# Elementwise work of a decoder layer moved from GpSimd to VectorE, with operands in PSUM

## The chip, the core and the metric

The kernel runs on one core of a Trainium2 chip. The metric is the time of one execution on the device, in microseconds, as the median of several executions. "TensorE", "VectorE", "ScalarE", "GpSimd" and "SyncE" are PE, DVE, ACT, POOL and SP in the profile.

## The reference

One decoder layer in float32 on 8 sequences of 256 tokens, width 512: retention attention with a GELU feed-forward network, a WKV recurrence over the context, and a mixture of experts with one shared expert. What matters here:

```python
x = x + attn(layernorm(x))          # retention, then x + gelu(h @ fc1 + b1) @ fc2 + b2
x = x + wkv(decay, first, layernorm(x), ctx)   # a, b: running sums over the 256 tokens
h = layernorm(x)
# experts: top 4 of 16 by sigmoid(h @ gate_w) + bias, weights renormalized
routed = sum_e combine[:, e] * (silu(h @ wg[e].T) * (h @ wu[e].T)) @ wd[e].T
shared = (silu(h @ sg.T) * (h @ su.T)) @ sd.T
x = x + routed + shared
```

## The kernel before, in words

The program has three parts. The first is attention (not touched). The second, `ffn_wkv_phase`, holds the feed-forward network, the WKV recurrence, the router and the shared expert. The third, `moe_phase`, builds the lists of tokens per expert and runs 47 units of routed experts.

Every float32 product on TensorE is made of three passes over "halves": a value is split into a rounded first half and the rest (value minus first half). ScalarE makes first halves, another engine the rest. This holds for weights, for the columns of x (`cols_halves`), and for hidden activations (`hidden_halves`).

**The middle loop.** The feed-forward network goes over 4 blocks of 512 tokens with 8 slices of weights each, 32 steps in all. Four steps make one turn (a "quarter", `m` = 0 to 7), and each turn also carries one batch of WKV, two turns behind: `slot(m, s)` with s = 0 to 3 on each engine. TensorE's slot is `first` (24 matmuls of 512 columns into `k_g_ps`), a few transposes, and `down` (24 matmuls into `k_d_ps`). TensorE's `first` of the next slot waits for `hidden_rest` (VectorE, L1452), the rest-half of the hidden activation, `k_hidden_halves<-k_g_ps`. VectorE's queue is in order: in slot 1 `keys` (L1309, L1311), `hidden_rest`, `values` (L1319); in slot 2 `routed` (L1397 to L1428, 16 small operations on 128x32 that pick the top four experts), `hidden_rest`, `sums` (L1325 to L1330); in slot 3 `hidden_rest`, `shares` (a reciprocal of 128x1024, L1336) and `quotient` (L1342).

GpSimd makes the rest-halves of the weights in each slot (`w1_rest` L950, `w2_rest` L955, 128x1024 each), and besides: `scales` (L961, L963, small), in slot 2 `xs_rest` (L974, the rest-half of the x columns of the batch before) and in slot 3 `x_add` (L969, the accumulator `acc` plus the layer's input x). ScalarE's slot 1 ends with `x_columns` (L1136, transposed x from PSUM `turns_ps` into `xT`), `logit_exps` (L1149, behind TensorE's router matmuls L1620) and `xs_first` (L1144, first half of the x columns, read from `xT`). SyncE loads the next weights as soon as GpSimd's rest of the old ones is done.

**The tail.** After the loop the last two batches `p` = 6 and `q` = 7 of WKV remain, and the shared expert in 8 groups g of 256 tokens. Their order is written out by hand on each engine. A group is: TensorE `s_first(g, 0)` and `s_first(g, 1)` (L1655, gate and up, 24 matmuls of 256 columns each), ScalarE `s_gated` (silu into `s_gate`, L1158) and `s_up_out` (copy of up into `s_up`, L1162), GpSimd `s_product` (L999), ScalarE `s_first_half` (L1170), GpSimd `s_rest` (L1003), TensorE `s_down(g)` (L1670, 12 matmuls of 512 columns), ScalarE `s_out` (two copies from PSUM, L1180) and GpSimd `s_add` (L1010, two additions into `acc`). In the tail GpSimd also makes `other_values`, `key_sum` and `value_sum` (L980, L984, L989) for p and q. `ranks()` (L1680) on TensorE waits for the routing of q; behind it `places()` (L2144 to L2188) and eight `hots` (four operations each, L2098 to L2105) on VectorE build the lists, and TensorE's list matmuls (L2281) come behind the last `s_down`.

## Time and profile before

| | |
|---|---|
| median of 3 runs | 1551.53 us (1546.08 to 1552.32) |
| the profiled execution | 1555.46 us, its span 1553.7 us |
| granted TensorE clock, mean over the span | 0.943 |
| busy: TensorE, VectorE, ScalarE, GpSimd | 1356.9, 959.4, 654.6, 816.0 us |
| chain that ended last | TensorE 36% of the span, VectorE 18%, issue 7%, DMA 7%, GpSimd 3%, ScalarE 2% |
| attention | to about 410 us |
| middle loop of the second part | about 425 to 864 us |
| tail of the second part and lists | about 868 to 1034 us |
| routed experts | to the end |

The rows quoted below come from one profiled execution. A row of a timeline gives the start in us from the span's beginning, the duration of the row, the engine, the line in the program, the operation, output<-inputs, partitions x elements, and how many instructions the row holds; brackets at its end give the idle time before it and what ended it.

### The profile page before, as it was taken

The page shows a single profiled execution, that of the slowest core. Times are in us where ns is not written, and L with a number is a line of the kernel's source. Part 1 is how long each engine was busy: PE and PEld are TensorE (multiplying, and loading weights), DVE is VectorE, ACT ScalarE, POOL GpSimd, SP SyncE. Part 2 cuts the span into 40 slices and gives each one's busy share as a digit, 9 for nine tenths or more (in the row PEclk, how much of TensorE's full clock was granted, in tenths as well). Part 3 has the DMA queues.
Part 4 walks back from the last instruction along what each step waited for, and adds up shares of the span by engine and source line. Part 5 has one row for each costly group of instructions (what it writes and reads, how often), then busy time and mean ns, then how long its engine had stood idle before and what let it go on. Part 6 is the DMA issues. An engine that isn't in the chain of part 4 may idle for free.

```text
span 1553.7 us, 23110 instructions
## 1 busy us (share of the span) xinstructions
PE 1356.9 (87%) x8176; PEld 1174.0 (76%) x8176; DVE 959.4 (62%) x1381; ACT 654.6 (42%) x1010; POOL 816.0 (53%) x582
## 2 busy tenths in 40 slices
PE   5999999997499999889889847759999989999994
PEld 4888888886368878678677746749988888888883
DVE  5454444443336568888788998666655566565562
ACT  4222222122246446356346413216556556655652
POOL 1323333321435544455355454527888888888883
PEclk9999999999579999999999877989999999999997
DMA  5000000000123232233223102126687786776765
GB/s 220 15 15 13 13 13 0 13 0 1 49 95 113 101 109 97 95 122 109 95 103 101 41 6 76 55 85 161 123 197 189 154 208 135 160 152 151 153 137 74
DMA packets 57016, 145.57 MB, mean 94 GB/s; under 512 B 14370, under 2 KB 14626, under 8 KB 53780
## 3 DMA queue, kind: packets, MB, share of 16 engines
q0 software_dynamic: 34592, 80.59, 23.5%
q1 hardware_dynamic: 22372, 64.30, 11.9%
q8 instruction: 32, 0.52, 0.1%
q14 instruction: 20, 0.16, 0.0%
HBM read 154.46 MB, written 33.03 MB: 121 GB/s over the span
## 4 chain that ended last, share of the span: by engine, by line
PE 36%; DVE 18%; issue 7%; DMA 7%; POOL 3%; ACT 2%; POOLq 0%; DVEq 0%; ACTq 0%
PE m_g_ps L2252 10%; PE k_g_ps L1578 8%; PE k_d_ps L1590 7%; DMA out<-m_y_rows_sb,m_y_at_sb 6%; PE m_d_ps L2265 4%; DVE k_bb_sb L1311 3%; DVE k_rank_sb L1414 2%; PE turns_ps L2238 2%; PE turns_ps L1600 1%; PE k_d_ps L1670 1%; DVE k_aa_sb L1319 1%; DVE m_w_halves_sb L2032 1%; POOL m_x_rows_sb L1917 1%; PE k_g_ps L1655 1%; POOL out L1950 1%
## 5 line engine op out<-in xcount | busy, mean ns | idle before, releaser
L2252 PE MATMUL m_g_ps<-m_xT_halves_sb,m_w_halves_sb 128*128 128x256 f32 x2256 | 287.0, 288 | 28.9 <-issue 18.8
L2252 PEld LDWEIGHTS m_g_ps<-m_xT_halves_sb,m_w_halves_sb 128*128 128x128 f32 x2256 | 278.3, 195 | 36.8 <-issue 36.3
L1578 PE MATMUL k_g_ps<-k_cols_halves_sb,k_w_halves_sb 128*128 128x512 f32 x768 | 194.3, 411 | 22.0 <-DVE k_hidden_halves_sb L1452 20.6
L1950 POOL DMA_INDIRECT out<-m_y_rows_sb,m_y_at_sb x94 | 181.8, 1934 | 45.7 <-issue 28.0
L1590 PE MATMUL k_d_ps<-k_w_halves_sb,k_hidden_halves_sb 128*128 128x512 f32 x768 | 191.4, 404 | 4.9 <-DVE k_hidden_halves_sb L1452 4.9
L1578 PEld LDWEIGHTS k_g_ps<-k_cols_halves_sb,k_w_halves_sb 128*128 128x128 f32 x768 | 152.0, 200 | 57.8 <-issue 23.4
L1590 PEld LDWEIGHTS k_d_ps<-k_w_halves_sb,k_hidden_halves_sb 128*128 128x128 f32 x768 | 146.1, 194 | 38.4 <-DVE k_hidden_halves_sb L1452 5.3
L950 POOL TENSOR_TENSOR k_w_halves_sb<-k_w_raw_sb,k_w_halves_sb 128x1024 fp32r<-128x1024 f32 x34 | 82.9, 2437 | 126.3 <-ACT k_w_halves_sb L1078 126.2
L531 PE MATMUL proj_ps<-attn_w_halves_sb,hT_halves_sb 128*128 128x512 f32 x576 | 143.2, 403 | 1.6 <-DVE hT_halves_sb L371 1.6
L1917 POOL DMA_INDIRECT m_x_rows_sb<-xn_rows,m_x_at_sb x94 | 104.8, 1114 | 64.4 <-DVE m_x_at_sb L2075 30.4
L2265 PE MATMUL m_d_ps<-m_w_halves_sb,m_hidden_halves_sb 128*128 128x512 f32 x564 | 136.8, 391 | 0.0
L1907 POOL DMA_INDIRECT m_w_raw_sb<-moe_w,m_w_at_sb x94 | 115.6, 1230 | 28.6 <-issue 26.2
L531 PEld LDWEIGHTS proj_ps<-attn_w_halves_sb,hT_halves_sb 128*128 128x128 f32 x576 | 108.0, 191 | 28.2 <-DVE attn_w_halves_sb L471 1.7
L219 POOL TENSOR_TENSOR qk_rows_sb<-rot_cos_sb,rot_sin_sb 128x512 f32<-128x512 f32 x32 | 40.9, 1278 | 166.7 <-DVE rot_sin_sb L385 166.7
L2265 PEld LDWEIGHTS m_d_ps<-m_w_halves_sb,m_hidden_halves_sb 128*128 128x128 f32 x564 | 103.0, 188 | 19.5
L1995 ACT ACTIVATE m_hidden_halves_sb<-m_hidden_sb 128x512 fp32r<-128x512 f32 x47 | 29.7, 632 | 200.6 <-DVE m_hidden_sb L2053 200.6
L2032 DVE TENSOR_TENSOR m_w_halves_sb<-m_w_raw_sb,m_w_halves_sb 128x2048 fp32r<-128x2048 f32 x47 | 108.5, 2308 | 7.5 <-ACT m_w_halves_sb L1969 7.5
L2082 DVE TENSOR_SCALAR m_y_at_sb<-m_list_sb 128x2 int32 (+1 forms) x47 | 9.2, 196 | 150.0 <-DMA out<-m_y_rows_sb,m_y_at_sb 150.0
L955 POOL TENSOR_TENSOR k_w_halves_sb<-k_w_raw_sb,k_w_halves_sb 128x1024 fp32r<-128x1024 f32 x33 | 83.7, 2536 | 28.9 <-ACT k_w_halves_sb L1084 28.9
L1969 ACT ACTIVATE m_w_halves_sb<-m_w_raw_sb 128x2048 fp32r<-128x2048 f32 x47 | 90.6, 1927 | 6.7 <-DMA m_w_raw_sb<-moe_w,m_w_at_sb 6.6
L224 POOL TENSOR_TENSOR norm_small_sb<-norm_small_sb,minus_half_sb 128x32 f32<-128x32 f32 x8 | 43.5, 5439 | 87.1 <-DVE norm_small_sb L418 87.1
L1090 ACT ACTIVATE k_g_ps<-k_g_ps,k_fc_b_sb 128x512 f32<-128x512 f32 x64 | 42.3, 661 | 87.6 <-PE k_g_ps L1578 87.5
(267 smaller groups left out, 2544.7 us busy)
## 6 DMA issues: line engine op xcount, KB each, us to landing
k_w_raw_sb<-ffn_w SPq DMA_DIRECT2D x64, 512.0 KB, 3.6
xin_sb<-x SPq DMA_DIRECT2D x8, 512.0 KB, 3.4
k_x_sb<-x SPq DMA_DIRECT2D x8, 512.0 KB, 4.2
k_vT_sb<-ctx SPq DMA_DIRECT2D x8, 512.0 KB, 3.4
xn_rows<-k_xn_rows_of_batch_sb SPq DMA_DIRECT2D x8, 512.0 KB, 3.0
out<-acc SPq DMA_DIRECT2D x16, 256.0 KB, 2.0
scores_masked_sb_sb<-attn_w SPq DMA_DIRECT2D x3, 1024.0 KB, 7.4
qk_rows_sb<-attn_w SPq DMA_DIRECT2D x2, 1024.0 KB, 7.4
```

The costliest lines, as they stand in the source:

```text
L531: last = pe.matmul(bank, hT[:, i, st, k, :], whl[:, j, w, k, :], start=(n == 0 and k == 0), stop=(n == 2 and k == KC - 1))
L950: pool.tensor_tensor(w1h[:, par, 1, :], raw1[:, :], w1h[:, par, 0, :].bitcast(F32), ALU.subtract).then_inc(w1_lo, 1)
L955: pool.tensor_tensor(w2h[:, par, 1, :], raw2[:, :], w2h[:, par, 0, :].bitcast(F32), ALU.subtract).then_inc(w2_lo, 1)
L1578: last = pe.matmul(gps[:, c, :], w1(par, x, k, c), cols[:, y, k, bass.ds(j * TB, TB)], start=(m == 0 and k == 0), stop=(m == 2 and k == KC ...
L1590: last = pe.matmul(dps[:, t, :], hh[:, par, x, c, t * P:(t + 1) * P], w2(par, y, c), start=(e == 0 and m == 0 and c == 0), stop=(e == FS - ...
L1907: pool.indirect_dma_start(buf[:, par, :], None, src, bass.IndirectOffsetOnAxis(w_at[:, at, :], 0), bounds_check=(NE + 1) * P - 1, oob_is_e ...
L1917: pool.indirect_dma_start(xr[:, g.par, h, :], None, xn, bass.IndirectOffsetOnAxis(x_at[:, g.par, h:h + 1], 0))\
L1950: pool.indirect_dma_start(out, bass.IndirectOffsetOnAxis(y_at[:, g.par, h:h + 1], 0), y[:, g.par, h, :], None, compute_op=ALU.add)\
L1969: act.activation(w1h[:, g.par, 0, :], raw1[:, g.par, :], ACT.Copy).then_inc(w1_hi, 1)
L2032: dve.tensor_tensor(w1h[:, g.par, 1, :], raw1[:, g.par, :], w1h[:, g.par, 0, :].bitcast(F32), ALU.subtract).then_inc(w1_lo, 1)
L2252: last = pe.matmul(gps[:, g.par, part, c, :], w1h[:, g.par, i, w:w + P], xh[:, g.par, j, k, :], start=(m == 0 and k == 0), stop=(m == 2 an ...
L2265: last = pe.matmul(dps[:, h, :], hh[:, g.par, i, c, h * P:(h + 1) * P], w2h[:, g.par, j, c * D:(c + 1) * D], start=(m == 0 and c == 0), st ...
```

## The change

GpSimd keeps the rest-halves of the weights, `scales` and `value_sum`. Everything else it did between elementwise tensors goes to VectorE:

- `x_add`: two additions of 128x512 in VectorE's slot 2, behind `routed` and ahead of `hidden_rest` (it was one of 128x1024 in GpSimd's slot 3).
- `xs_rest`: two operations of 128x512 that read the transposed x from PSUM; ScalarE's first halves of the x columns also come from PSUM, in `x_columns`, ahead of the router. TensorE's router (`logits`) overwrites that PSUM bank, so it now waits for the first of the two `xs_rest` operations.
- `s_product` reads the up part from PSUM and writes the product there, in place (`s_hid` is now `gps[:, 1, :]`); `s_rest` reads it there; `s_up_out` is gone. TensorE's next `s_first(g, 1)` waits for `s_rest` instead.
- `s_add` adds from PSUM (`k_d_ps`) into `acc`; `s_out` is gone, and TensorE's next `s_down` waits for `s_added`.
- `other_values` and `key_sum` of p and q: VectorE (`key_sums`).
- The hand-written orders of the tail are new on VectorE, ScalarE and TensorE, and the products, rests and additions of groups 4 to 7 are put between the operations of `places` and `hots`.

```diff
-            def x_add(b):
-                pool.wait_ge(x_loaded, 16 * (b + 1))
-                pool.wait_ge(c_rows_made, ST * (b + 1))
-                two = acc[:, bass.ds(ST * b, ST), :]
-                pool.tensor_tensor(two, two, xin[:, :, :], ALU.add).then_inc(x_added, 1)
...
+            def x_add(b):
+                dve.wait_ge(x_loaded, 16 * (b + 1))
+                for st in range(ST):
+                    last = dve.tensor_tensor(rows(b, st), rows(b, st), xin[:, st, :], ALU.add)
+                last.then_inc(x_added, 1)
+            def xs_rest(b):
+                ps = late if known(b) and b == B - 1 else xps
+                for st in range(ST):
+                    dve.wait_ge(xs_hi, ST * b + st + 1)
+                    dve.tensor_tensor(x_cols(1, b, st), turned_cols(ps, st), x_cols(0, b, st).bitcast(F32),
+                                      ALU.subtract).then_inc(xs_lo, 1)
...
+        def s_product(dve, g):
+            dve.wait_ge(s_gate_made, g + 1)
+            dve.wait_ge(s_first_up, 2 * g + 2)
+            dve.tensor_tensor(s_hid, s_gate, s_hid, ALU.mult).then_inc(s_hid_made, 1)
+        def s_rest(dve, g):
+            dve.wait_ge(s_hid_hi, g + 1)
+            dve.tensor_tensor(hh[:, g % 2, 1, :, 0:S], s_hid.rearrange("p (c t) -> p c t", c=IC),
+                              hh[:, g % 2, 0, :, 0:S].bitcast(F32), ALU.subtract).then_inc(s_hid_lo, 1)
+        def s_add(dve, g):
+            for st in range(ST):
+                dve.wait_ge(s_down_up, ST * g + st + 1)
+                dve.tensor_tensor(rows(g, st), dps[:, st, :], rows(g, st), ALU.add).then_inc(s_added, 1)
+        s_gate = raw1[:, 0:IC * S]
+        s_hid = gps[:, 1, :]
...
             def logits(b):
                 pe.wait_ge(xT_copied, ST * b + ST)
-                ps = late if last_one else xps
+                if last_one:
+                    pe.wait_ge(logits_exp, b)
+                else:
+                    pe.wait_ge(xs_lo, ST * b + 1)
...
             value_sum(p)
-            xs_rest(p - 1, xT[:, :, :, :])
-            s_product(1)
-            s_add(0)
...
             value_sum(q)
-            s_product(2)
             scales(p, 1, ln2_stats, ln2_step)
...
             quotient(p)
+            s_rest(dve, 1)
             keys(q)
+            y_rows(p)
             values(q)
-            y_rows(p)
             y_stats(p)
+            s_add(dve, 1)
+            s_product(dve, 2)
+            key_sums(q)
+            ln_rows(p, 1, ln2_step, rows2_made)
             shares(q)
-            ln_rows(p, 1, ln2_step, rows2_made)
+            s_rest(dve, 2)
+            xs_rest(p)
             quotient(q)
+            s_add(dve, 2)
+            s_product(dve, 3)
...
             for q in range(HOTS):
                 hots(q)
+                if q == 0:
+                    done.s_add(dve, 6)
+                    done.s_product(dve, 7)
+                if q == 1:
+                    done.s_rest(dve, 7)
+                if q == 2:
+                    done.s_add(dve, 7)
```

The order of VectorE's instructions around two places of slots 1 and 2 of a turn, before (`k_ev`, `k_bb`, `k_aa` are the WKV products and sums):

```order
L1309 TENSOR_TENSOR k_ev_sb<-k_ek_sb,k_vT_sb 128x1024
L1311 SCALAR_TENSOR_TENSOR k_bb_sb<-k_keep_sb,k_ek_sb 128x256 x4
L1452 TENSOR_TENSOR k_hidden_halves_sb<-k_g_ps,k_hidden_halves_sb 128x512 x2
L1319 SCALAR_TENSOR_TENSOR k_aa_sb<-k_keep_sb,k_ev_sb 128x256 x4
L1397 TENSOR_SCALAR k_score_sb<-k_score_sb 128x32
```

and now, in the program changed (its line numbers are its own; L1384 is `xs_rest`):

```order
L1222 TENSOR_TENSOR k_ev_sb<-k_ek_sb,k_vT_sb 128x1024
L1224 SCALAR_TENSOR_TENSOR k_bb_sb<-k_keep_sb,k_ek_sb 128x256 x4
L1370 TENSOR_TENSOR k_hidden_halves_sb<-k_g_ps,k_hidden_halves_sb 128x512 x2
L1384 TENSOR_TENSOR k_cols_halves_sb<-turns_ps,k_cols_halves_sb 128x4x128 x2
L1232 SCALAR_TENSOR_TENSOR k_aa_sb<-k_keep_sb,k_ev_sb 128x256 x4
L1315 TENSOR_SCALAR k_score_sb<-k_score_sb 128x32
```

The split of the x columns stands behind the hidden rest and ahead of the value scans. Further on, at the end of `routed`, before:

```order
L1424 TENSOR_REDUCE k_total_sb<-k_chosen_sb 128x2
L1426 RECIPROCAL k_total_sb<-k_total_sb 128x2
L1428 TENSOR_TENSOR expert_weights<-k_chosen_sb,k_total_sb 128x2x16
L1452 TENSOR_TENSOR k_hidden_halves_sb<-k_g_ps,k_hidden_halves_sb 128x512 x2
L1325 TENSOR_TENSOR k_ev_sb<-k_ek_sb,k_vT_sb 128x1024
```

and now (L1376 is `x_add`):

```order
L1344 RECIPROCAL k_total_sb<-k_total_sb 128x2
L1346 TENSOR_TENSOR expert_weights<-k_chosen_sb,k_total_sb 128x2x16
L1376 TENSOR_TENSOR acc<-acc,k_x_sb 128x512 x2
L1370 TENSOR_TENSOR k_hidden_halves_sb<-k_g_ps,k_hidden_halves_sb 128x512 x2
L1239 TENSOR_TENSOR k_ev_sb<-k_ek_sb,k_vT_sb 128x1024
```

The two additions stand between the last routing operation and the hidden rest. The tail on VectorE behind the last `ln_rows(q, 0)`, before:

```order
L1309 TENSOR_TENSOR k_ev_sb<-k_ek_sb,k_vT_sb 128x1024
L1311 SCALAR_TENSOR_TENSOR k_bb_sb<-k_keep_sb,k_ek_sb 128x256 x4
L1319 SCALAR_TENSOR_TENSOR k_aa_sb<-k_keep_sb,k_ev_sb 128x256 x4
L1397 TENSOR_SCALAR k_score_sb<-k_score_sb 128x32
L1399 RECIPROCAL k_score_sb<-k_score_sb 128x32
L1401 TENSOR_TENSOR k_biased_sb<-k_score_sb,k_expert_bias_sb 128x32
```

and now (L839, L843 and L849 are `s_product`, `s_rest` and `s_add`, L1239 and L1241 `key_sums`, L1254 the reciprocal of `shares`):

```order
L839 TENSOR_TENSOR k_g_ps<-k_w_raw_sb,k_g_ps 128x512
L1222 TENSOR_TENSOR k_ev_sb<-k_ek_sb,k_vT_sb 128x1024
L1224 SCALAR_TENSOR_TENSOR k_bb_sb<-k_keep_sb,k_ek_sb 128x256 x4
L1384 TENSOR_TENSOR k_cols_halves_sb<-turns_ps,k_cols_halves_sb 128x4x128 x2
L1232 SCALAR_TENSOR_TENSOR k_aa_sb<-k_keep_sb,k_ev_sb 128x256 x4
L843 TENSOR_TENSOR k_hidden_halves_sb<-k_g_ps,k_hidden_halves_sb 128x2x256
L1239 TENSOR_TENSOR k_ev_sb<-k_ek_sb,k_vT_sb 128x1024
L1241 TENSOR_TENSOR k_ek_sb<-k_ek_sb,k_bb_sb 128x1024
L849 TENSOR_TENSOR acc<-k_d_ps,acc 128x512 x2
L1254 RECIPROCAL k_ek_sb<-k_ek_sb 128x1024
L1315 TENSOR_SCALAR k_score_sb<-k_score_sb 128x32
```

The product, rest and additions of group 0, the column split and the key sums have come in, and routing (L1315) moved behind the reciprocal.

## Rows read from the trace of the kernel before

**Rows 1.** The page: engines' busy time; the group of line 1090.

```profile
PE 1356.9 (87%) x8176; PEld 1174.0 (76%) x8176; DVE 959.4 (62%) x1381; ACT 654.6 (42%) x1010; POOL 816.0 (53%) x582
...
L1090 ACT ACTIVATE k_g_ps<-k_g_ps,k_fc_b_sb 128x512 f32<-128x512 f32 x64 | 42.3, 661 | 87.6 <-PE k_g_ps L1578 87.5
```

**Rows 2.** Windows, tail: length, busy (count) of PE, PEld, DVE, ACT, POOL; PEclk, DMA, GB/s.

```profile
868.00:956.00 88.00, 58.28 (x366) 54.98 (x367) 79.93 (x111) 31.32 (x53) 46.21 (x33) 0.77 0.11 42
```

**Rows 3.** Timeline of VectorE, a turn of the middle loop: start, duration, engine, line.

```profile
725.10 1.26 DVE L1452 TENSOR_TENSOR k_hidden_halves_sb<-k_g_ps,k_hidden_halves_sb 128x512 fp32r<-128x512 f32 x2
726.28 2.42 DVE L1319 TENSOR_TENSOR_SCAN k_aa_sb<-k_keep_sb,k_ev_sb 128x256 f32<-128x256 f32 x4
...
730.15 4.52 DVE L1414 TENSOR_TENSOR_SCAN k_rank_sb<-k_ones_sb,k_nover_sb,k_ties_sb 128x16 f32<-128x16 f32 x2
734.71 2.32 DVE L1417 SCALAR_TENSOR_TENSOR k_chosen_sb<-k_rank_sb,k_ties_sb 128x32 f32<-128x32 f32 x1
...
740.14 2.18 DVE L1428 TENSOR_TENSOR expert_weights<-k_chosen_sb,k_total_sb 128x32 f32<-128x32 f32 x1
742.23 1.27 DVE L1452 TENSOR_TENSOR k_hidden_halves_sb<-k_g_ps,k_hidden_halves_sb 128x512 fp32r<-128x512 f32 x2
```

**Rows 4.** Timeline of GpSimd (POOL), the same turn.

```profile
729.86 2.41 POOL L950 TENSOR_TENSOR k_w_halves_sb<-k_w_raw_sb,k_w_halves_sb 128x1024 fp32r<-128x1024 f32 x1 [6.40 <-ACT k_w_halves_sb L1078]
732.23 2.40 POOL L955 TENSOR_TENSOR k_w_halves_sb<-k_w_raw_sb,k_w_halves_sb 128x1024 fp32r<-128x1024 f32 x1
734.58 2.40 POOL L974 TENSOR_TENSOR k_cols_halves_sb<-k_xT_sb,k_cols_halves_sb 128x1024 f32 x1
737.00 2.38 POOL L950 TENSOR_TENSOR k_w_halves_sb<-k_w_raw_sb,k_w_halves_sb 128x1024 fp32r<-128x1024 f32 x1
739.92 2.34 POOL L955 TENSOR_TENSOR k_w_halves_sb<-k_w_raw_sb,k_w_halves_sb 128x1024 fp32r<-128x1024 f32 x1 [0.54 <-ACT k_w_halves_sb L1084]
742.22 2.36 POOL L969 TENSOR_TENSOR acc<-acc,k_x_sb 128x1024 f32 x1
```

**Rows 5.** Timeline of VectorE in the tail: the rank scans beside an idle GpSimd.

```profile
941.20 0.40 DVE L1414 TENSOR_TENSOR_SCAN k_rank_sb<-k_ones_sb,k_nover_sb,k_ties_sb 128x16 f32<-128x16 f32 x2
```

**Rows 6.** Timeline of TensorE (PE), the turn of rows 3.

```profile
725.80 1.85 PE L1620 MATMUL turns_ps<-k_gate_w_sb,k_xT_sb 128*128 128x16 f32 x16
...
733.09 5.60 PE L1590 MATMUL k_d_ps<-k_w_halves_sb,k_hidden_halves_sb 128*128 128x512 f32 x24
743.05 7.89 PE L1578 MATMUL k_g_ps<-k_cols_halves_sb,k_w_halves_sb 128*128 128x512 f32 x24 [4.36 <-DVE k_hidden_halves_sb L1452]
```

**Rows 7.** Windows: the matmuls behind the stall of rows 6; columns as in rows 2.

```profile
743.05:751.00 7.95, 7.95 (x25) 6.37 (x26) 5.57 (x5) 1.26 (x2) 1.53 (x1) 0.71 0.51 182
```

**Rows 8.** Timeline of VectorE, routed experts: both inputs in SBUF, 128x512.

```profile
1058.28 0.69 DVE L2058 TENSOR_TENSOR m_hidden_halves_sb<-m_hidden_sb,m_hidden_halves_sb 128x512 fp32r<-128x512 f32 x1 [0.70 <-ACT m_hidden_halves_sb L1995]
```

**Rows 9.** Timeline of VectorE in the tail: its start, the last normalization, the last routing.

```profile
867.00 1.23 DVE L1342 TENSOR_TENSOR k_ek_sb<-k_ev_sb,k_ek_sb 128x1024 f32<-128x1024 f32 x1
...
937.64 1.00 DVE L1288 TENSOR_SCALAR k_xn_rows_of_batch_sb<-acc,k_mean_var_sb,k_rstd_sb 128x512 f32<-128x512 f32 x2 [1.10 <-POOL k_rstd_sb L963]
...
953.80 1.08 DVE L1428 TENSOR_TENSOR expert_weights<-k_chosen_sb,k_total_sb 128x32 f32<-128x32 f32 x1
```

**Rows 10.** Timeline of TensorE, second layers of the shared expert, tail.

```profile
968.26 3.06 PE L1670 MATMUL k_d_ps<-k_w_halves_sb,k_hidden_halves_sb 128*128 128x512 f32 x12 [1.59 <-POOL k_hidden_halves_sb L1003]
...
998.76 5.28 PE L1670 MATMUL k_d_ps<-k_w_halves_sb,k_hidden_halves_sb 128*128 128x512 f32 x12 [4.08 <-POOL k_hidden_halves_sb L1003]
```

**Rows 11.** Groups of VectorE, 868 to 956 us: xcount, busy us, mean ns.

```profile
L1319 DVE TENSOR_TENSOR_SCAN k_aa_sb<-k_keep_sb,k_ev_sb 128x256 f32<-128x256 f32 x8 | 8.7, 1151 | 0.0
L1311 DVE TENSOR_TENSOR_SCAN k_bb_sb<-k_keep_sb,k_ek_sb 128x256 f32<-128x256 f32 x4 | 6.7, 1724 | 0.0
...
L1408 DVE TENSOR_TENSOR k_over_sb<-k_biased_sb,k_top_sb 128x32 f32<-128x32 f32 x3 | 4.5, 1489 | 0.1
```

**Rows 12.** Timeline of VectorE: building the lists goes on.

```profile
1006.62 0.94 DVE L2098 TENSOR_TENSOR m_row_hot_sb<-m_place_row_starts_sb,k_routing_consts_sb 128x752 f32<-128x752 f32 x1 [11.20 <-PE turns_ps L2281]
```

More of the change, by code:

```diff
@@ L1131, in x_columns @@
                     act.wait_ge(logits_up, b)
-                    act.wait_ge(xs_lo, b)
+                ps = late if last else xps
                 for st in range(ST):
@@ L1493, in slot @@
                 elif w and s == 1:
+                    if before:
+                        xs_rest(b - 1)
                     values(b)
```

165 lines of the change are left out of this document (51 added, 114 removed).

## The prediction

> **What bounds the kernel now.** The page comes first: TensorE is busy 87% of the span, VectorE 62%, GpSimd 53% [rows 1]. Such averages hide who waits, so the stretches come next. Between 868 and 956 us VectorE is busy 79.93 of 88 us and TensorE 58.28 [rows 2]: this stretch (the last two batches of the WKV part, with the first shared-expert groups between them) runs at VectorE's pace.
>
> The timeline of one turn of the middle loop shows why VectorE is slow. Two scans of 16 elements take 4.52 us and a 32-element operation (L1417) 2.32 [rows 3]; in the tail, with GpSimd idle, the same two scans take 0.40 [rows 5]. Laid beside GpSimd [rows 4], each long one ends when a GpSimd operation ends: the scans at 734.67 against 734.63, L1417 at 737.03 against 736.98, L1428 at 742.32 against 742.26. L1452, which reads one operand from PSUM, takes its usual 1.27 for two beside L969 on GpSimd. So in this kernel a VectorE operation with both inputs in SBUF and a GpSimd tensor_tensor exclude each other for a whole instruction, and between back-to-back GpSimd operations VectorE gets through one at a time; with a PSUM input it runs freely. That is what everything below rests on.
>
> Who pays is seen on TensorE [rows 6]: its second layer ends at 738.7, the next first layer starts at 743.05, 4.36 us later, released by L1452, which stood behind the routing operations. The 24 matmuls then take 7.89 instead of 5.60: the granted clock in 743.05 to 751 is 0.71 [rows 7], part of it at the lower level, after an idle engine. Five turns have this stall, 4.36 to 4.87 us each; in the last one VectorE, not TensorE, ends latest anyway.
>
> **The middle loop, per turn.** Off GpSimd go L974 and L969, 2.39 and 2.36 us [rows 4]. VectorE gets two splits from PSUM, 1.27 for both by L1452, which has the same shape and operands [rows 3], and two x additions of 128x512 with both inputs in SBUF, 0.69 each with nothing in the way [rows 8]. ScalarE reads PSUM four times instead of twice, but ahead of the router matmuls, where it used to sit waiting for them, and copies no 128x1024 tile behind them.
>
> Moved waits, on the clock of rows 3 to 6. The hidden split ends at 726.3, as before. The two new splits end at 727.55. TensorE's router matmuls now wait for the first of them, 727.0 instead of 725.80: 1.2 us lost, and the first layer behind them moves to 728.7. The value scans, 2.42, end at 729.9. GpSimd's next operation follows ScalarE's weight copy, which follows the router: it starts at 730.2, not 729.86. The routing chain starts at 729.9, so its third operation (L1401) waits for GpSimd until 732.6 and its fifth (L1408) until 735.0. Then L974 is no longer behind: GpSimd starts again only when the next weights have landed, as it did at 737.00, now about 737.35. Between 735.0 and there the rest of routing fits, about 2.2 us, and it ends at 737.2 instead of 742.3. The first x addition runs to 737.9. GpSimd, waiting since 737.35, goes ahead and the second addition ends at 740.9. L1452 follows: its first half is out at 741.5. TensorE ended its second layer at 739.8, so it stalls 1.7 us instead of 4.36. Pauses of 1.59 us left the clock up in this trace, one of 4.08 did not [rows 10], so the 2.3 to 2.5 us of slow matmuls should go too.
>
> Gain per turn: start of the first layer 743.05 to 741.55, 1.5 us, and 2.45 of clock: 3.95. Four turns: 15.8. In the fifth, VectorE's sums decide; their first instruction now meets GpSimd's last weight split, so the tail's start, the end of L1342 at 868.2 [rows 9], moves by only 0.9. The bounds of a turn: nothing gained, if routing meets one more GpSimd operation and both additions another; and 5.7, if TensorE doesn't stall at all.
>
> **The tail.** Removed from VectorE's stretch is blocked time. The four L1311 scans take 6.7 us where four unblocked take 2.42, and the eight L1319 ones 8.7 where they would take 4.8; L1408 takes 4.5 for three where 0.6 would do [rows 3, 11]. These are 12 us; L1311's other four and six further routing groups of the same view hold some 14 more: 26. GpSimd keeps only two value sums and the small scales there. Added to VectorE are four products and four splits (0.68 each, one PSUM operand), eight PSUM additions (0.68), six column splits (0.68) and the four 128x1024 operations of the key sums (1.2 each): 19.7 us. The net of 6 us is small against the reordering, so I followed the new order piece by piece. The first chain, that of the sixth batch, gets through 7 us earlier. The second loses this again: VectorE waits for the first layers of shared group 2 before its product (1.6 us), and the second normalization of the sixth batch now stands behind GpSimd's second value sum, whose keys come late (3.3 us idle); the sixth batch's transposes are then late for ScalarE's half of group 2. The last normalization starts at 942.7, 5 us later than at 937.64; but with four groups' elementwise work done the routing of the last batch, its small operations unblocked, ends at 952.5 instead of 954.9 [rows 9], and TensorE has group 3's second layer behind it already, where before it still had it ahead.
>
> From there on five groups go through TensorE, 8.8 us each at full rate; before, each had a pause of 1.2 to 1.7 us for GpSimd's L1003 and the last one 4.08 with a slow second layer of 5.28 [rows 10]. Now VectorE interleaves products and splits with building the lists. It is late for two splits (1.7 and 1.4 us) and badly for the last, which stands behind a whole one-hot group of 3.85 us: TensorE waits 5 us and runs its last second layer slowly, as before. It ends at 997.1 instead of 1004.0, and the list building of [rows 12] restarts at 999.8 instead of 1006.62. One pair of additions (1.27) now stands in that VectorE-paced stretch. Tail: 6.8 - 1.3 = 5.5 us, the 0.9 included. Its bounds: -6 (VectorE late for every group by as much as for the last) to +14 (no group pauses and the last split in time).
>
> At the price of a PSUM operand row and rule differ. L1452 with a PSUM operand takes 1.27 for two, L2058 with SBUF only 0.69 for one [rows 3, 8]: no surcharge, and none in the sum. The products also write PSUM in place, which no VectorE row shows; the nearest is ScalarE's L1090, in place in PSUM, 0.66 for 512 columns [rows 1]. I take 0.68; 0.8 as the upper bound would be 1 us over eight. The Trainium skill, VectorE: DVE Perf Modes, section on the TRN2 errata, gives VectorE a fixed 58 cycles for SBUF sources and 120 for PSUM ones. By that (an estimate) the 48 operations moved to PSUM operands would add 3 us; this trace does not show it.
>
> Outside these stretches attention and the routed experts keep their instructions, and I cost them at nothing. The stores of the result, which the first scatter of the experts waits for, can end a few us later; the cover is the list building and the first unit's whole work, tens of us, and if it were gone the first scatter would wait those few us. **Sum:** 15.8 + 5.5 = 21.3 us off the profiled execution, 1555.5 to 1534.2 us. The median shown, 1551.53, lies 3.9 lower; with the same gain it gives 1530.
>
> **Rivals.**
> 1. The added work eats the gain in the loop. For: 1.27 + 1.38 us of it stand exactly in front of the late L1452, and TensorE pays 1.2 for the router; if one more GpSimd operation of 2.4 us comes between, a turn gains 0 to 1. Against: the exclusion costs routing over 8 us per turn now, and 2 of the 6 GpSimd operations beside it go [rows 4]. Time: 1551.5 - 3 - 5.5, about 1543 to 1547.
> 2. No stall left. If both additions slip in before GpSimd's restart, L1452 is out at 739 and the turn gains 5.7: 22.8 + 5.5, and 3 more in the last turn, since its sums then start 3 us earlier: 1520. Against: in the walk above 0.15 us separates routing's end from GpSimd's restart, and the second addition needs 1.3; possible, not likely. The rule in the Trainium skill, SBUF — State Buffer, section on who interferes with whom, that the first to start holds the pair for the whole instruction, makes this a matter of which comes first.
> 3. The other side: VectorE is the bound and the long small operations don't shrink, because a VectorE operation of two SBUF inputs is as often held by the weight splits that stay (four of the six [rows 4]). Then each turn is longer by what is added, 2.65 us plus the router's 1.2: 19 us over five turns, and the tail, 19.7 us of additions in a stretch that VectorE fills at 91% [rows 2], longer by 5 to 10. Time: 1577. It decides from the point where less than 2.65 us of blocking per turn goes away. Against: L1417 at 2.32 was held by L974 alone, which goes.
>
> **Chances.** Forecast 0.6 (1522 to 1541), rival 1 0.17, rival 2 0.15, rival 3 0.08. A measurement can tell 0.5%, 7.8 us, from no change. Faster by more: the forecast, rival 2 and a part of rival 1 (0.06), 0.81; within it the rest of rival 1 and a little of rival 3, 0.13; slower 0.06. The range, 1515 to 1547, takes in rival 1 and most of rival 2.
>
> **What would show it.** Right: the router waits about 1.2 us for the new split; L1417, L1420 and L1428 fall to 0.2 us; the stall before the fourth first layer of a turn is 1 to 2 us and its matmuls take 5.6; GpSimd is busy some 90 us less; the last shared second layer waits 4 to 6 us for its split. Wrong: small routing operations still at 2.3 us behind one another, the stall at 4 us or more, or the lists starting no earlier against the tail's start than the 138 us of now.

## The result, and the profile after

The change makes the kernel faster. Its median is 1528.12 us (1526.91 to 1532.67, 4 runs) beside 1548.8 us of the kernel before on the same chip (1538.56 to 1552.32, 4 runs); the ratio is 0.9883, with a 95% interval of 0.9853 to 0.9913, so 13 to 23 us. On another chip it was 0.9879 (after_again, below).

The page after, the engines' busy time, answers to the first of [rows 1]:

```profile
PE 1348.8 (88%) x8176; PEld 1168.5 (77%) x8176; DVE 942.4 (62%) x1449; ACT 640.4 (42%) x994; POOL 724.2 (47%) x530
```

GpSimd lost 91.8 us of busy time (816.0 before). VectorE was given that work and is busy 17 us less than before (959.4): what it lost is time in which its operations were held.

The timeline of VectorE in the turn that answers to [rows 3] (L1384 is the new column split, L1376 the x addition, L1370 the hidden split, which was L1452):

```profile
711.53 1.27 DVE L1384 TENSOR_TENSOR k_cols_halves_sb<-turns_ps,k_cols_halves_sb 128x512 fp32r<-128x512 f32 x2
712.72 2.42 DVE L1232 TENSOR_TENSOR_SCAN k_aa_sb<-k_keep_sb,k_ev_sb 128x256 f32<-128x256 f32 x4
...
715.64 2.35 DVE L1319 TENSOR_TENSOR k_biased_sb<-k_score_sb,k_expert_bias_sb 128x32 f32<-128x32 f32 x1
...
718.31 2.03 DVE L1326 TENSOR_TENSOR k_over_sb<-k_biased_sb,k_top_sb 128x32 f32<-128x32 f32 x1
...
721.26 0.21 DVE L1338 TENSOR_TENSOR expert_mask<-k_over_sb,k_chosen_sb 128x32 f32<-128x32 f32 x1
...
722.17 0.22 DVE L1346 TENSOR_TENSOR expert_weights<-k_chosen_sb,k_total_sb 128x32 f32<-128x32 f32 x1
722.28 3.49 DVE L1376 TENSOR_TENSOR acc<-acc,k_x_sb 128x512 f32<-128x512 f32 x2
725.69 1.28 DVE L1370 TENSOR_TENSOR k_hidden_halves_sb<-k_g_ps,k_hidden_halves_sb 128x512 fp32r<-128x512 f32 x2
```

GpSimd in the same turn, which answers to [rows 4]:

```profile
715.54 2.40 POOL L966 TENSOR_TENSOR k_w_halves_sb<-k_w_raw_sb,k_w_halves_sb 128x1024 fp32r<-128x1024 f32 x1 [6.83 <-ACT k_w_halves_sb L1027]
717.90 2.39 POOL L971 TENSOR_TENSOR k_w_halves_sb<-k_w_raw_sb,k_w_halves_sb 128x1024 fp32r<-128x1024 f32 x1
722.76 2.46 POOL L966 TENSOR_TENSOR k_w_halves_sb<-k_w_raw_sb,k_w_halves_sb 128x1024 fp32r<-128x1024 f32 x1 [2.47 <-ACT k_w_halves_sb L1027]
```

And TensorE, which answers to [rows 6]:

```profile
712.35 1.93 PE L1576 MATMUL turns_ps<-k_gate_w_sb,k_xT_sb 128*128 128x16 f32 x16 [1.14 <-DVE k_cols_halves_sb L1384]
...
719.66 5.60 PE L1543 MATMUL k_d_ps<-k_w_halves_sb,k_hidden_halves_sb 128*128 128x512 f32 x24
726.52 5.69 PE L1531 MATMUL k_g_ps<-k_cols_halves_sb,k_w_halves_sb 128*128 128x512 f32 x24 [1.25 <-DVE k_hidden_halves_sb L1370]
```

The reader sees the forecast turn: two routing operations are held until a GpSimd operation ends (717.99 beside 717.94, 720.34 beside 720.29), the later ones take 0.2, the second x addition is held by GpSimd's restart at 722.76, and the stall is 1.25 us with matmuls at full rate.

Not every turn is like that. The turn above is `m` = 5. In three of the five turns from `m` = 3 on (3, 6 and 7) the pattern is this one, here turn 3, all engines in order of time:

```profile
607.85 1.93 PE L1576 MATMUL turns_ps<-k_gate_w_sb,k_xT_sb 128*128 128x16 f32 x16 [1.13 <-DVE k_cols_halves_sb L1384]
609.63 7.33 PE L1531 MATMUL k_g_ps<-k_cols_halves_sb,k_w_halves_sb 128*128 128x512 f32 x24
...
617.75 1.29 DVE L1376 TENSOR_TENSOR acc<-acc,k_x_sb 128x512 f32<-128x512 f32 x2
...
619.45 2.39 POOL L966 TENSOR_TENSOR k_w_halves_sb<-k_w_raw_sb,k_w_halves_sb 128x1024 fp32r<-128x1024 f32 x1 [3.69 <-ACT k_w_halves_sb L1027]
```

And the window of its 24 matmuls behind the router (length, busy and count of PE, PEld, DVE, ACT, POOL, then the clock, DMA share, GB/s):

```profile
609.60:617.00 7.40, 7.40 (x27) 5.96 (x27) 7.12 (x15) 4.63 (x6) 4.72 (x2) 0.77 0.25 80
```

The clock of TensorE is at its lower level (1.2 GHz instead of 2.4) for part of the matmuls behind the router, 0.77 granted over the window, after 1.13 us of idle and the router's narrow matmuls: 7.33 instead of 5.7. GpSimd's restart comes later with it, 11.6 us behind the router's start instead of 10.4, both x additions get through in 1.29, and there is no stall. In the five profiles that were made of a loop of this order, each of the turns 3 to 6 has slow matmuls (1.6 us, in one turn 2.5 and a slow router besides) or a stall of 1.2 us, never both, and the loop takes 272.9 to 274.0 us in all five.

**Where the 28.7 us between the two profiled executions lie.** From the first layer of turn 3 (578.41 before, 571.19 after) to the tail's start (868.28 and 844.15) the loop takes 289.9 before and 273.0 after: 16.9 us. From there to the experts' first gather 166.9 and 165.5: 1.5. The routed experts differ by 3.1. The other 7.2 lie ahead of turn 3, where they are chance: a second profile of the changed kernel started its turn 3 at 580.20, 9.0 later than the first. So the two stretches that the forecast speaks of gave 18.4 us of the 28.7, and the medians differ by 20.7. Four rows of the tail after, VectorE and TensorE in order of time:

```profile
900.20 1.00 DVE L1201 TENSOR_SCALAR k_xn_rows_of_batch_sb<-acc,k_mean_var_sb,k_rstd_sb 128x512 f32<-128x512 f32 x2 [3.28 <-POOL k_rstd_sb L979]
...
928.47 0.18 DVE L1315 TENSOR_SCALAR k_score_sb<-k_score_sb 128x32 f32<-128x32 f32 x1 [3.82 <-ACT k_score_sb L1091]
...
971.78 4.94 PE L1626 MATMUL k_d_ps<-k_w_halves_sb,k_hidden_halves_sb 128*128 128x512 f32 x12 [5.27 <-DVE k_hidden_halves_sb L843]
...
979.31 0.94 DVE L2055 TENSOR_TENSOR m_row_hot_sb<-m_place_row_starts_sb,k_routing_consts_sb 128x752 f32<-128x752 f32 x1 [7.58 <-PE turns_ps L2252]
```

### The profile page after: what moved, and what is told of

It reads as the page before. It is cut to its first block, busy times and chain, and to the rows that moved or that the text cites. A ratio compares the mean times of both kernels' runs of the same rounds, so it can differ in the third digit from the quotient of the medians.

```text
span 1525.0 us, 23063 instructions
## 1 busy us (share of the span) xinstructions
PE 1348.8 (88%) x8176; PEld 1168.5 (77%) x8176; DVE 942.4 (62%) x1449; ACT 640.4 (42%) x994; POOL 724.2 (47%) x530
## 4 chain that ended last, share of the span: by engine, by line
PE 34%; DVE 16%; issue 9%; DMA 8%; POOL 4%; ACT 1%; POOLq 0%; DVEq 0%; ACTq 0%
PE k_g_ps L1531 9%; PE k_d_ps L1543 8%; PE m_g_ps L2223 7%; DMA out<-m_y_rows_sb,m_y_at_sb 7%; PE m_d_ps L2236 3%; DVE k_bb_sb L1224 3%; PE k_d_ps L1626 2%; POOL m_x_rows_sb L1874 2%; PE k_g_ps L1611 1%; PE turns_ps L1553 1%; PE turns_ps L2209 1%; DVE m_w_halves_sb L1989 1%; DVE m_xT_halves_sb L2001 1%; POOL out L1907 1%; DVE k_ek_sb L1254 1%
## 5 line engine op out<-in xcount | busy, mean ns | idle before, releaser
L1907 POOL DMA_INDIRECT out<-m_y_rows_sb,m_y_at_sb x94 | 186.5, 1984 | 43.7 <-issue 21.9
L1531 PE MATMUL k_g_ps<-k_cols_halves_sb,k_w_halves_sb 128*128 128x512 f32 x768 | 189.7, 405 | 8.0 <-DVE k_hidden_halves_sb L1370 6.5
L1543 PE MATMUL k_d_ps<-k_w_halves_sb,k_hidden_halves_sb 128*128 128x512 f32 x768 | 185.6, 395 | 0.0
L1543 PEld LDWEIGHTS k_d_ps<-k_w_halves_sb,k_hidden_halves_sb 128*128 128x128 f32 x768 | 142.9, 189 | 31.6 <-issue 3.0
L1864 POOL DMA_INDIRECT m_w_raw_sb<-moe_w,m_w_at_sb x94 | 111.2, 1183 | 28.6 <-issue 26.5
L971 POOL TENSOR_TENSOR k_w_halves_sb<-k_w_raw_sb,k_w_halves_sb 128x1024 fp32r<-128x1024 f32 x33 | 84.6, 2564 | 27.0 <-ACT k_w_halves_sb L1033 27.0
L1939 ACT ACTIVATE m_xT_halves_sb<-turns_ps 128x512 fp32r<-128x512 f32 x94 | 50.9, 599 | 47.3 <-PE turns_ps L2209 47.3
```

The lines of the kernel that those rows point to most:

```text
L971: pool.tensor_tensor(w2h[:, par, 1, :], raw2[:, :], w2h[:, par, 0, :].bitcast(F32), ALU.subtract).then_inc(w2_lo, 1)
L1531: last = pe.matmul(gps[:, c, :], w1(par, x, k, c), cols[:, y, k, bass.ds(j * TB, TB)], start=(m == 0 and k == 0), stop=(m == 2 and k == KC ...
L1543: last = pe.matmul(dps[:, t, :], hh[:, par, x, c, t * P:(t + 1) * P], w2(par, y, c), start=(e == 0 and m == 0 and c == 0), stop=(e == FS - ...
L1864: pool.indirect_dma_start(buf[:, par, :], None, src, bass.IndirectOffsetOnAxis(w_at[:, at, :], 0), bounds_check=(NE + 1) * P - 1, oob_is_e ...
L1907: pool.indirect_dma_start(out, bass.IndirectOffsetOnAxis(y_at[:, g.par, h:h + 1], 0), y[:, g.par, h, :], None, compute_op=ALU.add)\
```

## The experiments

Ratios are to the kernel before as it ran on the same chip; the chips differ by some us, so the ratios, not the medians, are compared. Two ratios of 4 to 12 executions each can be told apart from 0.004 to 0.005 on. "Loop" runs from the first layer of turn 3 (by its weights; TensorE makes it in the last slot of turn 2, the third first layer ahead of the router) to the tail's start, "shared" from there to the end of the last shared second layer, both in the one profiled execution.

| kernel | median us | ratio, 95% interval | loop | shared |
|---|---|---|---|---|
| before | 1548.8 | 1 | 289.9 | 135.8 |
| changed | 1528.1 | 0.9883 (0.9853 to 0.9913) | 273.0 | 132.6 |
| after_again | 1530.3 | 0.9879 (0.9846 to 0.9912) | 274.0 | 132.4 |
| loop_only | 1541.1 | 0.9932 (0.9907 to 0.9957) | 272.9 | 135.5 |
| tail_only | 1551.1 | 0.9989 (0.9962 to 1.0017) | 285.5 | 132.7 |
| x_add_back | 1529.7 | 0.9855 (0.9826 to 0.9883) | 267.3 | 132.3 |
| xs_rest_back | 1557.2 | 1.0030 (1.0001 to 1.0060) | 294.3 | 132.4 |
| pool_twice | 1536.8 | 0.9937 (0.9915 to 0.9959) | 279.8 | 132.7 |
| splits_from_sbuf | 1547.0 | 1.0004 (0.9978 to 1.0029) | 289.6 | 133.0 |
| sbuf_but_wait | 1536.0 | 0.9884 (0.9844 to 0.9924) | 272.9 | 132.6 |
| tail_order | 1523.7 | 0.9838 (0.9808 to 0.9867) | 273.0 | 128.8 |
| add_back_tail | 1524.3 | 0.9784 (0.9748 to 0.9820) | 267.4 | 124.2 |
| pool_behind_routing | 1523.7 | 0.9808 (0.9771 to 0.9845) | 267.7 | 127.5 |
| gate_no_wait | 1514.0 | 0.9729 (0.9695 to 0.9763) | 259.8 | 128.6 |

**The changed kernel again.**

> The changed kernel once more, so that the others stand beside it on the same chip. 0.985 to 0.992 of the kernel before. Whether a turn has the 1.2 us stall may differ from the first profile; each turn has the router's wait of 1.13 to 1.16 us.

Three turns had the stall here (1.22 to 1.27), and one the slow matmuls. The last turn had neither and waits 8.42 us at the tail's start instead of 7.34.

**Loop or tail: loop_only and tail_only.**

```diff
 # loop_only: before.py, loop alone changed; the tail's x_columns, xs_first, xs_rest stay
+                    if before:
+                        xs_rest(b - 1)     # vector, slot 1
+                if s == 2:
+                    x_add(m)               # vector, slot 2
 # tail_only: after.py, these calls back on GpSimd in slots 2 and 3
```

> The kernel before with only the loop's part of the change (x additions in slot 2 and column splits in slot 1 on VectorE; everything after the loop, the last three column splits too, as before). Theory A (the gain is made in the loop, where GpSimd's operations held VectorE's small ones): 13 to 17 us off the kernel before, about 1534; the stall before a turn's fourth first layer 0 to 1.3 us instead of 4.4; the router waits 1.1 to 1.2 us per turn. Theory B (the loop gains little, what the profile shows there is the place of the clock's drops, and the gain is the tail's): under 6 us off, above 1543.

> The changed kernel with the loop's part undone (x additions and loop column splits on GpSimd again, the splits from the SBUF copy of x); the tail as changed. Theory A: 0 to 4 us off the kernel before, 1545 to 1549, stalls of 4.4 us before the fourth first layers with slow matmuls as before. Theory B: 10 us or more off. With loop_only the two should add up to what the whole change gives, within 3 us; if they don't, the parts help or hinder each other.

The loop alone gives 0.68%, 10.5 us, between the 13 to 17 of theory A and theory B's under 6; its interval, 6.6 to 14.4 us, reaches into A's range and not into B's. The tail alone gives 0.11%, 1.7 us, not to be told from nothing. Their profiles agree with A: the loop of loop_only takes 272.9, as in the changed kernel, with stalls of 1.22 and 1.21 in two turns and none in three; the shared part of tail_only takes 132.7, as there. Loop and tail together make 0.9921 beside 0.988 of the whole, a difference of 6 us that the intervals just cover, so whether the parts help each other stays open. That the two profiles of one unchanged loop, before's and tail_only's, take 289.9 and 285.5 shows how far one profiled execution can be trusted.

**Which part of the loop: x_add_back and xs_rest_back.** Each is the changed kernel with one function called on GpSimd again (`x_add` in slot 3, or `xs_rest` in slot 2 from `xT`). xs_rest_back changes two more things with it: ScalarE's first half of the x columns is made from `xT` again, behind the router's exponentials, and the router no longer waits for a split.

```diff
+                if s == 3:
+                    x_add(m)               # gpsimd, x_add_back
-                if s == 2:
-                    x_add(m)               # vector
 # xs_rest_back, abbreviated: slots 1 and 2
+                if s == 2 and before:
+                    xs_rest(b - 1)         # gpsimd, reads xT
-                    if before:
-                        xs_rest(b - 1)     # vector, slot 1
+                    xs_first(b - 1)        # scalar, behind logit_exps
-                    pe.wait_ge(xs_lo, ST * b + 1)   # router, in the loop
```

> The changed kernel with the x additions alone back on GpSimd, in slot 3. Theory A: VectorE's split follows routing directly, so no turn has the stall that is left (1.2 us in two of five); in slot 3 GpSimd's 2.4 us stand beside shares and quotient, which nobody but the last turn waits for. Within 3 us of the changed kernel, to either side: 1525 to 1531. If the x additions were what was worth moving: 1535 or more.

> The changed kernel with the loop's column splits alone back on GpSimd in slot 2, read from the SBUF copy. Theory A: GpSimd's L974 stands in slot 2 again, routing ends 2.4 us or more later, and the two x additions now stand behind it: a stall of 4 to 5.5 us in each turn with slow matmuls; the router no longer waits (1.1 us back). 12 to 18 us slower than the changed kernel, 1540 to 1547. If the splits' place did not matter: within 3 us of the changed kernel.

The x additions were not worth moving. With them back on GpSimd no turn has the 1.2 us stall, the wait at the tail's start falls from 7.34 to 4.69 us, and the loop is 5.7 us shorter; the ratio, 0.9855, is 0.003 better than the changed kernel's, a little less than the intervals can tell. With the column splits back the loop's whole gain is gone: the kernel is 0.3% slower than before and some 23 us behind the changed kernel, more than the 12 to 18 expected. How much of that is GpSimd's operation and how much the router's missing wait, splits_from_sbuf tells below. Turn 5 of xs_rest_back, engines in order of time:

```profile
733.87 4.51 DVE L1355 TENSOR_TENSOR_SCAN k_rank_sb<-k_ones_sb,k_nover_sb,k_ties_sb 128x16 f32<-128x16 f32 x2
...
738.29 2.40 POOL L997 TENSOR_TENSOR k_cols_halves_sb<-k_xT_sb,k_cols_halves_sb 128x1024 f32 x1
738.41 2.33 DVE L1358 SCALAR_TENSOR_TENSOR k_chosen_sb<-k_rank_sb,k_ties_sb 128x32 f32<-128x32 f32 x1
...
740.81 2.40 POOL L969 TENSOR_TENSOR k_w_halves_sb<-k_w_raw_sb,k_w_halves_sb 128x1024 fp32r<-128x1024 f32 x1
741.03 2.23 DVE L1363 TENSOR_TENSOR k_chosen_sb<-expert_mask,k_score_sb 128x32 f32<-128x32 f32 x1
...
743.71 2.31 DVE L1369 TENSOR_TENSOR expert_weights<-k_chosen_sb,k_total_sb 128x32 f32<-128x32 f32 x1
745.93 1.28 DVE L1399 TENSOR_TENSOR acc<-acc,k_x_sb 128x512 f32<-128x512 f32 x2
...
747.96 7.25 PE L1552 MATMUL k_g_ps<-k_cols_halves_sb,k_w_halves_sb 128*128 128x512 f32 x24 [5.57 <-DVE k_hidden_halves_sb L1393]
```

One more GpSimd operation (L997) in front of the next weights' L969 and routing is held to 746.0; the stall is 5.57, just above the 4 to 5.5 expected. It is longer than the 4.36 of before by the two x additions, 1.2 us, as they now stand in its path.

**The mechanism by itself: pool_twice.** x_add_back, with one GpSimd operation of slot 2 made twice.

```diff
                 pool.wait_ge(w1_hi, n + 1)
+                if b is not None:          # slot 2, from turn 3 on
+                    pool.tensor_tensor(w1h[:, par, 1, :], raw1[:, :], w1h[:, par, 0, :].bitcast(F32),
+                                       ALU.subtract).then_inc(twice, 1)
+                    pool.wait_ge(twice, b)
                 pool.tensor_tensor(w1h[:, par, 1, :], raw1[:, :], w1h[:, par, 0, :].bitcast(F32),
```

> The kernel x_add_back with GpSimd's first weight split of slot 2 made twice (the same values written again), from turn 3 on: three GpSimd operations in a row beside routing instead of two. Theory A (a VectorE operation with two SBUF inputs and a GpSimd tensor_tensor exclude each other whole): one more of the 128x32 operations of a turn takes 2 us or more (three instead of two), routing ends about 2.4 us later, and a stall of 1 to 3 us comes before the fourth first layer of each turn: 3 to 12 us slower than x_add_back. Theory B (the small operations are slow for a reason of their own): two slow ones per turn as before, no stall, within 2 us of x_add_back.

The groups of rank scans over the five turns (busy us, mean ns), of x_add_back and then of pool_twice:

```profile
L1348 DVE TENSOR_TENSOR_SCAN k_rank_sb<-k_ones_sb,k_nover_sb,k_ties_sb 128x16 f32<-128x16 f32 x10 | 2.0, 240 | 0.2
```

```profile
L1353 DVE TENSOR_TENSOR_SCAN k_rank_sb<-k_ones_sb,k_nover_sb,k_ties_sb 128x16 f32<-128x16 f32 x10 | 11.9, 1224 | 0.2
```

The extra operation adds a third held one to the two of each turn, in four turns a rank scan, as theory A says, and the kernel is slower by 0.8%, 12.7 us. The profiled loop is 12.4 us longer than that of x_add_back, 279.8 (569.17 to 848.92) beside 267.3, which is the whole of it and about one GpSimd operation per turn. The stall did not come where it was expected: none ahead of the fourth first layer, but 1.0 to 2.4 us in three turns ahead of the next transposes, which wait for VectorE's L1281, since the sums behind routing were late (4.6 us in all). The wait at the tail's start is 8.14 instead of 4.69, and TensorE, slow behind the router in four turns instead of three, is busy 261.2 us in the loop instead of 256.9.

**The router's wait: splits_from_sbuf.** The clock loss behind the router was not in the forecast, so its wait was taken away: both halves come from `xT`, and the router needs no split. Two waits of ScalarE, which `xT` as a source needs, come in besides (not shown); the control below has them too.

```diff
-                    act.activation(x_cols(0, b, st), turned_cols(ps, st), ACT.Copy).then_inc(xs_hi, 1)
+                    act.activation(x_cols(0, b, st), xT[:, st, :, :], ACT.Copy).then_inc(xs_hi, 1)
-                    dve.tensor_tensor(x_cols(1, b, st), turned_cols(ps, st), x_cols(0, b, st).bitcast(F32),
+                    dve.tensor_tensor(x_cols(1, b, st), xT[:, st, :, :], x_cols(0, b, st).bitcast(F32),
-                    pe.wait_ge(xs_lo, ST * b + 1)
```

> The changed kernel, with both halves of the loop's x columns made from the SBUF copy of x instead of from PSUM (still on VectorE, in the same place), so that the router need not wait for a split. Theory A (the router's wait of 1.15 us and the clock drop behind it in three of five turns, matmuls at 7.3 instead of 5.7, are the price of reading PSUM): no wait ahead of the router, its matmuls and the next 24 at full rate, 7 to 10 us faster than the changed kernel. VectorE's splits keep 0.69 each with two SBUF inputs, as GpSimd is idle at that time. Theory B (the wait only moves, as VectorE's split then still precedes the value scans): within 2 us of the changed kernel.

Both theories fell: no wait, the 24 matmuls behind the router at 5.75 in every turn, and yet all of the change's gain is gone. The same turn, engines in order of time:

```profile
716.93 4.58 DVE L1236 TENSOR_TENSOR_SCAN k_aa_sb<-k_keep_sb,k_ev_sb 128x256 f32<-128x256 f32 x4
718.37 2.60 POOL L966 TENSOR_TENSOR k_w_halves_sb<-k_w_raw_sb,k_w_halves_sb 128x1024 fp32r<-128x1024 f32 x1 [5.46 <-ACT k_w_halves_sb L1027]
720.93 2.78 POOL L971 TENSOR_TENSOR k_w_halves_sb<-k_w_raw_sb,k_w_halves_sb 128x1024 fp32r<-128x1024 f32 x1
721.44 2.31 DVE L1319 TENSOR_SCALAR k_score_sb<-k_score_sb 128x32 f32<-128x32 f32 x1
...
725.63 2.39 POOL L966 TENSOR_TENSOR k_w_halves_sb<-k_w_raw_sb,k_w_halves_sb 128x1024 fp32r<-128x1024 f32 x1 [1.92 <-ACT k_w_halves_sb L1027]
725.79 2.31 DVE L1342 TENSOR_TENSOR expert_mask<-k_over_sb,k_chosen_sb 128x32 f32<-128x32 f32 x1
...
728.89 3.43 DVE L1380 TENSOR_TENSOR acc<-acc,k_x_sb 128x512 f32<-128x512 f32 x2
...
733.07 7.28 PE L1536 MATMUL k_g_ps<-k_cols_halves_sb,k_w_halves_sb 128*128 128x512 f32 x24 [4.93 <-DVE k_hidden_halves_sb L1374]
```

GpSimd's weight rest follows ScalarE's weight copy, which follows the router. Without the router's wait it starts at 718.37, 1.4 us into the value scans, which now take 4.58 instead of 2.42; routing starts 2.2 us late with its first operation held (2.31), L1342 is caught by GpSimd's next weight rest, the second x addition by the one behind it (at 729.38), and the stall is 4.93. The loop takes 289.6 us (567.80 to 857.37), 16.6 more than the changed kernel's, where the ratios differ by 19 us. That is as long as the loop before, 289.9 and 285.5: two operations fewer on GpSimd, and without the router's wait nothing gained. A new theory: the router's wait is worth its place in time, since it holds GpSimd behind the scans. It also divides what xs_rest_back lost: of the 21.3 us of its loop the missing wait by itself is worth 16.6, and the rest, 4.7, goes with the operation back on GpSimd and ScalarE's copy back behind the router.

**Its control: sbuf_but_wait.** One line more, the wait back, though nothing needs it:

```diff
+                    pe.wait_ge(xs_lo, ST * b + 1)
```

> splits_from_sbuf (19 us slower than the changed kernel) with one thing more: the router waits for the first split again, though it no longer needs to. Both halves of the x columns still come from SBUF. Theory A (what the router's wait is worth is its place in time: ScalarE's logit exponentials and the weight copy behind them come later, so GpSimd starts behind the value scans instead of inside them): the time of the changed kernel, within 4 us, value scans 2.42 instead of 4.58, L1319 (routing's first) 0.15, two held operations of routing instead of three or four. Theory B (it is the SBUF source of the splits that costs): stays near 1547, stalls of 4.9 us.

0.9884, the changed kernel's ratio, with value scans of 2.43, two held routing operations, stalls of 1.21 and 1.22. The loop is the changed kernel's too, 272.9. One wait on TensorE that protects no data makes the kernel 1.2% faster. It settles that the SBUF source costs nothing here: two splits from `xT` take 1.28, from PSUM 1.27.

**The tail: tail_order and add_back_tail.**

```diff
-            value_sum(q)
             scales(p, 1, ln2_stats, ln2_step)
+            value_sum(q)
...
                     done.s_product(dve, 7)
-                if q == 1:
                     done.s_rest(dve, 7)
-                if q == 2:
-                    done.s_add(dve, 7)
...
             set_y_at(Unit(0, 0))
+            done.s_add(dve, 7)
```

> The changed kernel with three pieces of the tail in another order: GpSimd's second scales of batch 6 ahead of its last value sum, the split of group 7 right behind its product instead of behind a one-hot group, the last pair of shared additions behind the list building. Theory A (the places where the tail's gain was lost are these): VectorE's 3.3 us wait at the second normalization of batch 6 goes, the wait ahead of the last second layer falls from 5.3 to under 2 us and its 12 matmuls from 4.9 to about 3; from the tail's start to the first gather of the experts 5 to 9 us less than the 165.5 of the changed kernel. Theory B (other chains are as long): under 2 us less.

> x_add_back and tail_order together: the changed kernel with the x additions on GpSimd in slot 3 and the three pieces of the tail moved. The two gains (0.003 and 0.004 of the kernel before) stand in different stretches and should add: 0.979 to 0.983 of the kernel before, about 1520. If x_add_back's gain was only chance: 0.984.

From the tail's start to the first gather 161.7 us instead of 165.5, below the 5 to 9 expected and above theory B; 0.4% in the ratio. The last group in tail_order and in add_back_tail:

```profile
970.55 4.60 PE L1626 MATMUL k_d_ps<-k_w_halves_sb,k_hidden_halves_sb 128*128 128x512 f32 x12 [2.21 <-DVE k_hidden_halves_sb L843]
```

```profile
967.82 3.03 PE L1640 MATMUL k_d_ps<-k_w_halves_sb,k_hidden_halves_sb 128*128 128x512 f32 x12 [2.21 <-DVE k_hidden_halves_sb L846]
```

The wait fell from 5.27 to 2.21, not to under 2, and in tail_order the matmuls still ran slowly. The 3.28 us ahead of the second normalization went, but beside the value sum its two operations took 2.85 instead of 1.00, so only 1.5 of it was gained. Both edits together give 0.9784 where 0.979 to 0.983 was expected. Beside tail_order that is 0.0054 better and beside x_add_back 0.0071, where the intervals can tell about 0.0047: each edit gains something when made on top of the other, the x additions' part by little more than the noise.

**Giving GpSimd's slack to VectorE: pool_behind_routing and gate_no_wait.** tail_order, and in slot 2 of a turn:

```diff
+                if s == 2 and before:
+                    pool.wait_ge(route, RS * b)
                 w1_rest(n + 2, s % 2)
                 w2_rest(n + 1, (s + 1) % 2)
```

> tail_order with GpSimd waiting, in slot 2 of each turn, until routing has ended before it makes the two weight rests (x additions and splits on VectorE as in the change). Theory A (the exclusion is a matter of which starts first, and GpSimd has slack): no operation of routing over 0.4 us, routing ends 4 us earlier, both x additions in 1.3 us, no stall before the fourth first layer in any turn, 3 to 8 us faster than tail_order. Against it: GpSimd's rests 3.3 us later push the next weights' loads; if those become the bound, a new wait of TensorE for the weights' rests shows, and it is slower.

> pool_behind_routing (GpSimd waits for the end of routing) with both halves of the loop's x columns from SBUF and no wait of the router for a split: the edit that made splits_from_sbuf 19 us slower than the changed kernel, now with GpSimd held by a semaphore instead of by the router's wait. Theory A (the router's wait is worth something only as what holds GpSimd behind VectorE's scans): here its removal is a gain: no idle ahead of the router, value scans 2.42, no operation of routing over 0.4 us, no stall ahead of the fourth first layers; 5 to 12 us faster than pool_behind_routing (1.13 us of wait five times, and the clock drop behind it in some turns). Theory B (removing the wait costs by itself, for a reason not seen yet): slower than pool_behind_routing by 5 us or more.

With the semaphore routing takes 3.3 us, none of its operations over 0.40, and no turn has the stall, though the second x addition is still held (3.48 for two, where 1.3 was expected); TensorE never waits for weights. The loop is 5.3 us shorter, but the time only 0.3% better than tail_order's, within the intervals. With the router's wait taken away besides, the edit that cost splits_from_sbuf everything now gains another 0.8%, and the kernel is 2.7% faster than before, 1.5% faster than the change. A stretch of 222 us in the loop, of the changed kernel and then of gate_no_wait (columns as above):

```profile
578.00:800.00 222.00, 214.97 (x999) 174.78 (x998) 200.33 (x243) 118.95 (x172) 93.45 (x52) 0.98 0.33 111
```

```profile
578.00:800.00 222.00, 221.97 (x1051) 181.76 (x1050) 197.22 (x253) 124.93 (x184) 102.08 (x55) 1.00 0.34 115
```

TensorE is busy 221.97 of 222 us, at its full clock: the loop is now bound by matmuls alone, up to its last turn.

## Why the prediction was right, and where it missed

1. **Mechanism.** The exclusion and who pays for it held. pool_twice shows the exclusion by itself: one GpSimd operation more per turn, one held operation more and 12.4 us more of loop. sbuf_but_wait, splits_from_sbuf and pool_behind_routing show that the moment of GpSimd's start decides. The Trainium skill, SBUF — State Buffer, section Who interferes with whom, says that a VectorE instruction with two SBUF inputs contends with a GpSimd instruction that reads SBUF, that the shared port pair is an exclusive lock, and that issue order decides who blocks. The traces agree: L1319 and L1326 end 0.05 us behind the GpSimd operations beside them (717.99, 720.34 above), and none of routing is held where GpSimd starts behind it.
2. **The turn walked through.** From the router's start routing was to end 10.2 us later, GpSimd to restart at 10.35 and the next first layer to start at 14.55; the turn above has 10.0, 10.4 and 14.2. The router's wait, forecast as 1.2, is 1.14.
3. **The loop's sum.** 16.7 us forecast for five turns, 16.9 found in the two profiles, 14.7 on the mean of two profiles of the old loop. A stall and the slow matmuls behind it belong together, so the turns are parted here where those matmuls end, at the second layer behind them, before and then after:

```profile
583.85 5.60 PE L1590 MATMUL k_d_ps<-k_w_halves_sb,k_hidden_halves_sb 128*128 128x512 f32 x24
...
808.46 5.60 PE L1590 MATMUL k_d_ps<-k_w_halves_sb,k_hidden_halves_sb 128*128 128x512 f32 x24
```

```profile
576.63 5.60 PE L1543 MATMUL k_d_ps<-k_w_halves_sb,k_hidden_halves_sb 128*128 128x512 f32 x24
...
785.63 5.60 PE L1543 MATMUL k_d_ps<-k_w_halves_sb,k_hidden_halves_sb 128*128 128x512 f32 x24
```

So four turns gained 15.6 us (224.6 before, 209.0 after) where 15.8 was forecast, and the last turn 1.3 (59.8 and 58.5) where 0.9 was. The total of the four hides two mis-sized terms that cancel. "The 2.3 to 2.5 us of slow matmuls should go too" left out that the router's new wait brings slow matmuls of its own: 1.6 us in two of these turns. And the stall, forecast at 1.7 in each, 6.8 in all, came to 1.19 and 1.25 in two turns and to nothing in the two with slow matmuls, where both x additions got through ahead of GpSimd's restart, which was rival 2's step. The one cost 3.2 us and the other gave 4.4; that they are of like size is luck.

4. **"1.2 us lost" at the router.** This term was right in size and wrong in meaning. The walk had GpSimd start at 730.2, after the scans' end at 729.9, and did not ask what became of that 0.3 us without the wait. splits_from_sbuf did: without the five waits of 1.15 us the loop is 16.6 us longer and the kernel 19 us slower, with all the work still off GpSimd. The forecast booked the gain to L974's and L969's leaving and the wait as a cost; the runs show that the gain comes only with the two together, or with another hold on GpSimd (gate_no_wait).
5. **The x additions.** They were costed at 2×0.69 and a possible block, with nothing gained. By x_add_back they cost the change 5.7 us of loop.
6. **The tail.** Forecast: 4.6 us beyond its start; found: 1.5 to the first gather, 1.7 in tail_only. The last group's wait of 5 us (5.27) and the 3.3 us at the second normalization (3.28) came as forecast. The step that failed is the last batch's routing, "ends at 952.5", 85.2 us after the tail's start: it ends at 87.7, as the router's matmuls for that batch now stand behind group 3's second layer on TensorE, 4.13 us, and VectorE waits 3.82 for them. That is 2.5 of the 3.1 us missing at the first gather. I counted it a gain that TensorE "has group 3's second layer behind it already".
7. **No surcharge for PSUM.** The term of zero held: the eight products and splits of the shared groups take 0.63 to 0.70 each, and the pair of splits 1.27 from PSUM as against 1.28 from SBUF. By the Trainium skill, VectorE: DVE Perf Modes, section on the TRN2 errata, the PSUM source should take 62 cycles more; these rows show none of it.

Rivals 1 and 3 did not come: the added work was 2.65 us per turn, while routing takes 7.3 us (715.1 to 722.4 in the turn above) instead of 13.6 (728.7 to 742.3, [rows 3]). 1530 was 2 us off the median, and the 21.3 us of the sum stand beside 18.4 found in its two stretches, with a loop term right by two errors that cancel and a tail gain beyond its start three times too big.
